# First batch of a mixer block: shift and scale on 128 partitions straight from a matmul, and fills, bias splits and lows moved behind its norms

## The chip, the core and the metric

One core of a Trainium2 chip runs the whole program. The metric is the device time of one execution in microseconds (us). The kernel before takes 2008.95 us, the median of three executions (2008.63 to 2011.93).

## What is computed

The input `x` has 16 sequences (batches) of 512 tokens with 256 features. A small product gives six rows of 256 numbers for each sequence (shift, scale and gate of two halves):

```python
mod = (_silu(L0_c) @ L0_wmod).reshape(L0_c.shape[0], 6, 1, -1)
sa, ca, ga, sb, cb, gb = (mod[:, 0], ..., mod[:, 5])
ga = (2 * (ga >= 0) - 1) * jnp.maximum(jnp.abs(ga), 0.25)
h = _layernorm(x, axis=-1) * (1 + ca) + sa
x = x + ga * _L0_attn_ref(h, ...)      # layernorm(h), windowed attention, gate, scan, MLP
h = _layernorm(x, axis=-1) * (1 + cb) + sb
x = x + gb * _L0_ffn_ref(h, ...)       # 8 experts, the two best of each token
```

Inside `_L0_attn_ref`, `h` is normalized once more, projected to queries, keys, values, a gate and the drive of a scan, and attention runs over windows of 64 tokens. So ahead of the first projection of a sequence stand two layer norms in a row, with the shift and the scale between them.

## The kernel before, in words

The program has stages that follow each other behind barriers: `mixer` (attention, scan and gate, until some 810 us), `mlp` with the choice of experts, a plan, and the experts. The change touches `mixer` alone, and in it almost only what happens before and in batch 0.

`mixer` writes one instruction stream for each engine by hand. Engines meet at semaphores (`wait_ge`, `then_inc`), and the order on an engine is the order of the code. A batch is the body of a loop; batch 0 and the last are written out, the others are a hardware loop.

- **TensorE (PE)**: `modulation` multiplies SiLU(c) (16 columns, one for each sequence) by `wmod` into three PSUM banks of 16 rows x 512. `transpose_x(0)` turns the normalized tokens, `project_keys(0)` makes the keys; then in the body come queries, drive and values, and eight windows with the steps `s` = 0 to 10 (`scores_by_query`, `scores_by_key`, `values`). `scores_by_query` of window `s` waits for the maximum of the window before (`maxed`).
- **VectorE (DVE)**: for batch 0 the whole first norm (`moments`, `aggregate`, `refine`, `normalize_first`, lines 989 to 994), then `first_modulation` (a copy of 16 x 512 and `raise_scale`, 1 + scale), two `low_part` (the low float16 halves of weights), `add_drive`, then scale and shift (line 1004), the second norm (1006 to 1010), `split_x` (float16 low part of the tokens), and `low_keys`. In the body of batch 0 it makes the low parts of the queries (line 925), normalizes the next batch (`layer_norms`, part 2), makes three more low parts and `negate` ahead of step 0, and runs `other_modulation` (nine small operations on 16 partitions) in step 3. A step's maximum is line 937.
- **ScalarE (ACT)**: the high parts of the weights (`high_part`), `affine` (gain and bias on the turned tokens), copies of queries and values (`V`).
- **GpSimd (POOL)**: `constants` fills masks and buffers, the zeros of `Kz` (line 382) and `V` (line 387) among them; `split_rows` splits three bias rows into three bfloat16 parts (lines 323, 326); `blanks` fills zeros for the outputs. In the loop it makes the inverse root of the next batch (lines 101 to 104, twelve small operations) and its scale and shift (`modulate`).
- **SyncE (SP)** issues the loads and stores in code order. In batch 0, shift and scale go the long way: DVE copies 16 rows to SBUF, SP stores them to DRAM (`store_shift_and_scale`), waits, and loads the row of batch 0 repeated on 128 partitions (`load_modulation(0)`) into `shsc`:

```python
start.store_shift_and_scale(sp)
sp.wait_ge(start.mod_out.sem, 16)
load_modulation(0)
sp.wait_ge(s_norm0.sem, 4)
sp.wait_ge(s_h.sem, 2)
load(1)
start.copy_constants(sp)
body(0, True)
```

`body(0)` of SP spreads the low and high keys into `Kz` (line 533, waits for `k_lo`, which `low_keys` raises), stores the bias rows, keeps `h`, and stores the remaining rows of the modulation (`store_rest`), which waits for the last operation of `other_modulation`; the blanks and the loads of batch 2 stand behind that.

## Time and profile before

| what | us |
|---|---|
| device time, median of three (lowest, highest) | 2008.95 (2008.63, 2011.93) |
| device time of the profiled execution | 2012.55 |
| its span in the profile | 2010.8 |
| batch 0 of the mixer ready for its first window's maximum | 58.84 |
| the same of batch 1, of batch 2 | 113.14, 160.39 |
| end of the mixer | about 810 |

All rows come from the one profiled execution. Its device time is 1.75 us over its span, and 3.60 us over the median of the runs. Times in the timeline count from the start of the span. The span is cut here at the start: the question is what each engine does until about 115 us, and what the later stages do with a batch 0 that is ready at another time.

### The profile page before, as it was taken

The page shows a single profiled execution, that of the slowest core. Times are in us where ns is not written, and L with a number is a line of the kernel's source. Part 1 is how long each engine was busy: PE and PEld are TensorE (multiplying, and loading weights), DVE is VectorE, ACT ScalarE, POOL GpSimd, SP SyncE. Part 2 cuts the span into 40 slices and gives each one's busy share as a digit, 9 for nine tenths or more (in the row PEclk, how much of TensorE's full clock was granted, in tenths as well). Part 3 has the DMA queues.
Part 4 walks back from the last instruction along what each step waited for, and adds up shares of the span by engine and source line. Part 5 has one row for each costly group of instructions (what it writes and reads, how often), then busy time and mean ns, then how long its engine had stood idle before and what let it go on. Part 6 is the DMA issues. An engine that isn't in the chain of part 4 may idle for free. (4 is left out here: it accounts for less than half of the span.)

```text
span 2010.8 us, 65948 instructions
## 1 busy us (share of the span) xinstructions
PE 1771.6 (88%) x23596; PEld 1382.0 (69%) x23597; DVE 1438.2 (72%) x3305; ACT 974.9 (48%) x1750; POOL 1066.1 (53%) x1262
## 2 busy tenths in 40 slices
PE   3899999999999999698888988806999999999997
PEld 1666777777777777465565665605888888888886
DVE  5877878878878886498888888732666666666665
ACT  2344444444444444355545545304565655556564
POOL 5333334433333333257767677643666666666664
PEclk6999999999999999799988988857999999999998
DMA  4222222222222211244524434303554445454453
GB/s 147 65 70 72 71 71 60 60 62 66 64 63 62 64 53 45 87 142 137 151 93 136 130 110 138 92 11 92 95 95 89 89 92 92 93 91 88 91 94 56
DMA packets 157181, 174.94 MB, mean 87 GB/s; under 512 B 36676, under 2 KB 137735, under 8 KB 156864
## 3 DMA queue, kind: packets, MB, share of 16 engines
q1 hardware_dynamic: 102784, 96.91, 16.9%
q0 software_dynamic: 36352, 56.78, 15.1%
q10 hardware_dynamic: 17856, 18.37, 2.6%
q8 instruction: 163, 2.67, 0.6%
q14 instruction: 26, 0.21, 0.0%
HBM read 109.40 MB, written 53.99 MB: 81 GB/s over the span
## 5 line engine op out<-in xcount | busy, mean ns | idle before, releaser
L1924 POOL DMA_INDIRECT out<-experts_y,experts_entry x144 | 235.6, 1636 | 190.4 <-DVE experts_y L1900 163.3
L1865 DVE TENSOR_SCALAR experts_v<-experts_v 128x512 f32<-128x512 f32 x144 | 74.2, 516 | 219.8 <-ACT experts_v L1839 215.0
L828 ACT ACTIVATE mixer_prob<-mixer_sc 128x1024 f32<-128x1024 f32 x128 | 131.1, 1024 | 182.6 <-PE mixer_sc L682 182.6
L1839 ACT ACTIVATE experts_g<-experts_pg,x_b 128x256 f32<-128x256 f32 x288 | 120.7, 470 | 181.9 <-PE experts_pv L131 180.7
L1914 POOL DMA_INDIRECT experts_rows<-scratch_xs,experts_entry x144 | 172.7, 1199 | 59.2 <-issue 42.7
L937 DVE TENSOR_REDUCE w_mx<-mixer_sc 128x8 bf16<-128x1024 f32 x128 | 156.5, 1222 | 28.4 <-PE mixer_sc L656 28.4
L129 PE MATMUL experts_pg<-experts_xT,x_w 128*128 128x256 f16 x576 | 158.1, 275 | 11.4 <-issue 7.6
L1539 POOL DMA_INDIRECT scratch_queue<-mlp_entry,mlp_slot x128 | 133.7, 1044 | 51.0 <-issue 38.5
L129 PE MATMUL experts_py<-x_w,experts_hh 128*128 x576 | 157.8, 274 | 2.0 <-DVE experts_hl L1877 2.0
L131 PE MATMUL experts_py<-x_w,experts_hl 128*128 x576 | 157.8, 274 | 0.0
L130 PE MATMUL experts_py<-x_w,experts_hh 128*128 x576 | 157.8, 274 | 0.0
L131 PE MATMUL experts_pg<-experts_xT,x_w 128*128 128x256 f16 x576 | 157.6, 274 | 0.0
L130 PE MATMUL experts_pg<-experts_xT,x_w 128*128 128x256 f16 x576 | 157.6, 274 | 0.0
L129 PE MATMUL experts_pv<-experts_xT,x_w 128*128 128x256 f16 x576 | 157.3, 273 | 0.0
L130 PE MATMUL experts_pv<-experts_xT,x_w 128*128 128x256 f16 x576 | 157.3, 273 | 0.0
L131 PE MATMUL experts_pv<-experts_xT,x_w 128*128 128x256 f16 x576 | 157.2, 273 | 0.0
L1048 POOL TENSOR_TENSOR mixer_oTl<-mixer_on,mixer_oTh 128x128 f16<-128x128 f32 x128 | 54.8, 433 | 190.3 <-ACT mixer_oTh L838 186.7
L129 PE MATMUL mlp_po<-w_w_hi,mlp_hidh 128*128 128x256 f16 x512 | 145.4, 284 | 0.6 <-issue 0.5
L130 PE MATMUL mlp_po<-w_w_lo,mlp_hidh 128*128 128x256 f16 x512 | 144.8, 283 | 0.0
L131 PE MATMUL mlp_po<-w_w_hi,mlp_hidl 128*128 128x256 f16 x512 | 144.0, 281 | 0.0
L682 PE MATMUL mixer_sc<-mixer_Qh,w_Kz 64*128 64x128 f16 x2048 | 128.4, 216 | 0.0
L1550 POOL TENSOR_TENSOR mlp_xb<-mlp_xb,mlp_ga 128x256 f32<-128x256 f32 x64 | 68.8, 1075 | 101.5 <-DVE mlp_xb L1480 101.3
(372 smaller groups left out, 5769.4 us busy)
## 6 DMA issues: line engine op xcount, KB each, us to landing
mixer_x<-in_x SPq DMA_DIRECT2D x64, 128.0 KB, 2.9
w_Kz<-mixer_Kt SPq DMA_DIRECT2D x64, 128.0 KB, 2.6
mixer_hres<-mixer_h SPq DMA_DIRECT2D x16, 512.0 KB, 4.3
scratch_xs<-scratch_mod SPq DMA_DIRECT2D x64, 128.0 KB, 3.5
scratch_x<-mixer_x SPq DMA_DIRECT2D x16, 512.0 KB, 2.9
mlp_xa<-scratch_x SPq DMA_DIRECT2D x16, 512.0 KB, 4.2
mlp_stage<-in_x_w SPq DMA_DIRECT2D x16, 512.0 KB, 4.2
mlp_xb<-scratch_x SPq DMA_DIRECT2D x16, 512.0 KB
```

The costliest lines, as they stand in the source:

```text
L129: pe.matmul(out, lhs[0], rhs[0], start=start, stop=False)
L130: pe.matmul(out, lhs[0], rhs[1], start=False, stop=False)
L131: return pe.matmul(out, lhs[1], rhs[0], start=False, stop=stop)
L682: last = pe.matmul(sc[:, 2 + h, at:at + P], Kz[half_rows(h), j, i, c, keys], queries(q, h, c, n), start=False, stop=(c + j == 2 and i == 1))
L828: act.activation(prob[:, n % 2, :].rearrange("p (c j) -> p c j", c=2), sc[:, 2:4, :], ACT.Exp, scale=SCALE).then_inc(exped.sem, 1)
L937: dve.tensor_reduce(mx[:, s % 2, :].rearrange("p (h r) -> p h r", h=2)[:, :, 0:4], sc[:, 0:2, :].rearrange("p h (j k) -> p h j k", j=4), A ...
L1539: pool.indirect_dma_start(out=scratch["queue"], out_offset=bass.IndirectOffsetOnAxis(ap=slot[:, 2 * t + k:2 * t + k + 1], axis=0), in_=ent ...
L1550: pool.tensor_tensor(xb[:, t, :], xb[:, t, :], ga[:, 0, :], ALU.mult).then_inc(x2_gated.sem, 1)
L1839: act.activation(dst[:, q, f * ROWS:(f + 1) * ROWS], bank[:, q, f * ROWS:(f + 1) * ROWS], fn, bias=x["b1"][:, bass.ds(e, 1), bias + 2 * q ...
L1865: dve.tensor_scalar(v[:, q, :], v[:, q, :], -8.0, 10.0, ALU.max, ALU.min).then_inc(v_cut.sem, 1)
L1914: pool.indirect_dma_start(out=rows[:, s, t, :], out_offset=None, in_=scratch["xs"], in_offset=bass.IndirectOffsetOnAxis(ap=entry[:, s, t, ...
L1924: pool.indirect_dma_start(out=out, out_offset=bass.IndirectOffsetOnAxis(ap=entry[:, s, t, 0:1].bitcast(I32), axis=0), in_=y[:, s % 2, t, : ...
```

## The change

It does these things.

1. TensorE first multiplies SiLU(c) of sequence 0, one column repeated 128 times as the stationary operand, by the first 512 columns of `wmod`. The result (`row0`, a bank of `pj` that is free then) has shift and scale of batch 0 in every one of 128 partitions. DVE reads them there: `(1 + scale) * nrm` in one operation of each tile, then `+ shift`. Store, wait and load of `shsc` for batch 0 are gone.
2. On DVE, `first_modulation` and the low parts 0 and 1 go behind the second norm; `other_modulation` goes from step 3 of batch 0 to between `split_x(0)` and `low_keys(0)`; low parts 3 to 5 and `negate` go ahead of the normalization of batch 1.
3. On POOL, the fills of `Kz` and `V` and the bias split wait for the second norm (`s_norm1`), in the order `Kz`, split, `V`, blanks. ACT waits for the fill of `V` before its first copy into it, SP for that of `Kz`.
4. On SP, the first tile of `x` is loaded in two halves (so that the semaphore's count stays), and the loads of batch 1 and the copies of constants go ahead of the store of shift and scale.

```diff
@@ Startup
-        self.din, ..., self.n_rows, self.pm = din, w, scratch, out, n_rows, banks
+        self.din, ..., self.n_rows = din, w, scratch, out, n_rows
+        *self.pm, self.row0 = banks
@@ copy_constants
-        sp.wait_ge(self.bparts.sem, 1)
+        sp.wait_ge(self.made.sem, 2)
@@ modulation (PE)
         pe.wait_ge(self.silu_c.sem, 2)
+        pe.wait_ge(self.mod_in[0].sem, 16)
+        for k in range(KD):
+            last = pe.matmul(self.row0, self.sc[:, k, 0:1].to_broadcast([P, P]), self.wmod[:, k, 0:512],
+                             start=(k == 0), stop=(k == KD - 1))
+        last.then_inc(self.mod_mm.sem, 1)
         for n in range(3):
@@ constants (POOL)
-        step(pool.memset(self.w["Kz"][:].bitcast(F32), 0.0))
...
-        step(pool.memset(self.w["V"][:], 0.0))
         pool.sem_inc(self.made.sem, 1)
+
+    def spaces(self, pool):
+        pool.memset(self.w["Kz"][:].bitcast(F32), 0.0).then_inc(self.made.sem, 1)
+        self.split_rows(pool)
+        pool.memset(self.w["V"][:], 0.0).then_inc(self.made.sem, 1)
@@ SP, before the loop
-            load_x(0)
+            for part in (slice(0, P // 2), slice(P // 2, P)):
+                sp.dma_start(x[part, 0, :], din["x"][0, part, :]).then_inc(x_in.sem, 16)
+            for t in range(1, TT):
+                load_tile(0, t)
...
+            sp.wait_ge(s_norm0.sem, 4)
+            load_x(1)
+            start.copy_constants(sp)
             start.store_shift_and_scale(sp)
             sp.wait_ge(start.mod_out.sem, 16)
-            load_modulation(0)
-            sp.wait_ge(s_norm0.sem, 4)
-            sp.wait_ge(s_h.sem, 2)
-            load(1)
-            start.copy_constants(sp)
+            load_modulation(1)
             body(0, True)
@@ SP body, batch 0:  + wait start.made >= 3      @@ ACT body, batch 0, ahead of V:  + wait start.made >= 4
@@ DVE, body of batch 0
+                if isinstance(b, int) and b == 0:
+                    for j in range(3, 6):
+                        start.low_part(dve, j, start.low)
+                    start.negate(dve)
                 if not last:
                     layer_norms(dve, b + 1, 2)
                 for s in steps:
-                    if isinstance(b, int) and b == 0 and s == 0:
-                        for j in range(3, 6):
-                            start.low_part(dve, j, start.low)
-                        start.negate(dve)
...
-                    if isinstance(b, int) and b == 0 and s == 3:
-                        start.other_modulation(dve)
@@ DVE, before the loop
-            dve.wait_ge(x_in.sem, 16 * TT)
+            dve.wait_ge(x_in.sem, 16 * TT + 16)
...
             normalize_first(x, s_norm0)
-            start.first_modulation(dve)
-            start.low_part(dve, 0, start.low)
-            start.low_part(dve, 1, start.low)
             start.add_drive(dve)
+            dve.wait_ge(start.mod_mm.sem, 1)
             dve.wait_ge(s_norm0.sem, 4)
-            dve.wait_ge(x_in.sem, 16 * TT + 16)
-            for n, (i, op) in enumerate(((1, ALU.mult), (0, ALU.add))):
-                src = nrm if i == 1 else h
-                for t in range(TT):
-                    dve.tensor_tensor(h[:, t, :], src[:, t, :], shsc[:, i, :], op).then_inc(h_first.sem, 1)
-                dve.wait_ge(h_first.sem, 4 * n + 4)
+            for t in range(TT):
+                dve.scalar_tensor_tensor(out=h[:, t, :], in0=start.row0[:, D:], scalar=1.0, in1=nrm[:, t, :],
+                                         op0=ALU.add, op1=ALU.mult).then_inc(h_first.sem, 1)
+            dve.wait_ge(h_first.sem, 4)
+            for t in range(TT):
+                dve.tensor_tensor(h[:, t, :], h[:, t, :], start.row0[:, 0:D], ALU.add).then_inc(h_first.sem, 1)
...
             normalize_first(h, s_norm1)
+            start.low_part(dve, 0, start.low)
+            start.low_part(dve, 1, start.low)
+            start.low_part(dve, 2, start.low)
             start.parity(dve)
-            start.low_part(dve, 2, start.low)
+            start.first_modulation(dve)
             start.copy_modulation(dve, 1)
             start.copy_modulation(dve, 2)
             split_x(0)
+            start.other_modulation(dve)
             low_keys(0)
@@ POOL, before the loop
             start.constants(pool)
-            start.split_rows(pool)
+            pool.wait_ge(s_norm1.sem, 4)
+            start.spaces(pool)
             start.blanks(pool)
```

The first place is DVE between the two norms of batch 0. Before (`setup_stage`, `_lo`: weights and their low halves; `setup_mod`: the 16 rows; `mixer_shsc`: shift and scale from DRAM):

```order
L985 TENSOR_SCALAR mixer_nrm<-mixer_x,mixer_mv,mixer_rs 128x256 x3
L277 COPY setup_mod<-mixer_pm 16x512 [waits setup_mod_mm]
L282 TENSOR_SCALAR setup_mod<-setup_mod 16x256 [waits setup_mod_sb]
L257 TENSOR_TENSOR w_qk_lo<-setup_stage,w_qk_hi 128x1024 [waits setup_high]
L257 TENSOR_TENSOR w_v_lo<-setup_stage,w_v_hi 128x512 [waits setup_high]
L308 TENSOR_TENSOR setup_stage<-setup_stage,setup_added 128x256 [waits setup_job_in2]
L1004 TENSOR_TENSOR mixer_h<-mixer_nrm,mixer_shsc 128x256 [waits mixer_x_in,mixer_s_norm0]
```

And in the changed kernel (its own line numbers; `mixer_pj` is the bank with `row0`):

```order
L994 TENSOR_SCALAR mixer_nrm<-mixer_x,mixer_mv,mixer_rs 128x256 x3
L314 TENSOR_TENSOR setup_stage<-setup_stage,setup_added 128x256 [waits setup_job_in2]
L1008 SCALAR_TENSOR_TENSOR mixer_h<-mixer_pj,mixer_nrm 128x256 [waits mixer_s_norm0,setup_mod_mm]
L1008 SCALAR_TENSOR_TENSOR mixer_h<-mixer_pj,mixer_nrm 128x256 x3
L1012 TENSOR_TENSOR mixer_h<-mixer_h,mixer_pj 128x256 [waits mixer_h_first]
```

Four operations and the wait for the load of `shsc` left this place. The second place is DVE behind the second norm, up to the low keys, in the changed kernel (before, the second row, the fourth and fifth copies and `parity` alone stood ahead of `w_xTl`, and nothing between it and `mixer_Kt`):

```order
L258 TENSOR_TENSOR w_qk_lo<-setup_stage,w_qk_hi 128x1024 [waits setup_high]
L258 TENSOR_TENSOR w_v_lo<-setup_stage,w_v_hi 128x512 [waits setup_high]
L258 TENSOR_TENSOR w_drive_lo<-setup_stage,w_drive_hi 128x256 [waits setup_high]
...
L288 TENSOR_SCALAR setup_mod<-setup_mod 16x256 [waits setup_mod_sb]
...
L909 TENSOR_TENSOR w_xTl<-mixer_xTf,w_xTh 128x512 [waits mixer_xT_hi] x2
L293 TENSOR_SCALAR setup_sgn<-setup_mod 16x256 [waits setup_mod_sb]
L294 TENSOR_SCALAR setup_neg<-setup_mod 16x256
L296 SCALAR_TENSOR_TENSOR setup_mod<-setup_neg,setup_mod 16x256 [waits setup_mod_sb]
L299 SCALAR_TENSOR_TENSOR setup_mod<-setup_sgn,setup_mod 16x256 [waits setup_mod_sb]
...
L926 TENSOR_TENSOR mixer_Kt<-mixer_sc,mixer_Kt 128x512 [waits mixer_k_hi] x2
```

The nine operations of `other_modulation` now stand ahead of the low keys. The third place is POOL in the changed kernel, between the small constants and the loop:

```order
L391 MEMSET w_halfone 128x16 [waits setup_filled] x2
L395 MEMSET w_Kz 128x2304 [waits setup_filled,mixer_s_norm1]
L329 CAST setup_parts<-setup_brow 1x3x256 [waits setup_b_in]
L332 TENSOR_TENSOR setup_brow<-setup_brow,setup_parts 1x768 [waits setup_bparts]
L329 CAST setup_parts<-setup_brow 1x3x256 [waits setup_bparts]
L332 TENSOR_TENSOR setup_brow<-setup_brow,setup_parts 1x768 [waits setup_bparts]
L329 CAST setup_parts<-setup_brow 1x3x256 [waits setup_bparts]
L397 MEMSET w_V 128x4096 [waits setup_bparts]
```

All of this ran before the second norm, and now runs after it, beside the rows of the second place.

## Rows read from the trace of the kernel before

**Rows 1.** Windows: busy us by engine, clock, DMA; the mixer's steady part

```profile
160.00:700.00 540.00, 515.66 (x10482) 385.96 (x10481) 433.62 (x902) 242.63 (x386) 209.34 (x447) 1.00 0.23 63
```

**Rows 2.** Timeline of DVE, 13 to 36 us: start, duration, line, operation, [idle before]

```profile
13.68 0.16 DVE L977 SCALAR_TENSOR_TENSOR mixer_rs<-mixer_nt,mixer_rs 128x4 f32<-128x4 f32 x1
13.88 2.81 DVE L985 TENSOR_SCALAR mixer_nrm<-mixer_x,mixer_mv,mixer_rs 128x256 f32<-128x256 f32 x4
16.61 0.67 DVE L277 COPY setup_mod<-mixer_pm 16x512 f32<-16x512 f32 x1
17.32 3.13 DVE L282 TENSOR_SCALAR setup_mod<-setup_mod 16x256 f32<-16x256 f32 x1
20.38 1.20 DVE L257 TENSOR_TENSOR w_qk_lo<-setup_stage,w_qk_hi 128x1024 f16<-128x1024 f32 x1
...
25.78 3.49 DVE L1004 TENSOR_TENSOR mixer_h<-mixer_nrm,mixer_shsc 128x256 f32<-128x256 f32 x4 [3.27 <-DMA mixer_shsc<-scratch_mod]
29.31 1.43 DVE L1004 TENSOR_TENSOR mixer_h<-mixer_h,mixer_shsc 128x256 f32<-128x256 f32 x4
...
35.33 1.38 DVE L985 TENSOR_SCALAR mixer_nrm<-mixer_h,mixer_mv,mixer_rs 128x256 f32<-128x256 f32 x4
```

**Rows 3.** Timeline of POOL, 13 to 32 us

```profile
13.49 2.02 POOL L382 MEMSET w_Kz<- 128x2304 f32 x1
...
16.80 3.51 POOL L387 MEMSET w_V<- 128x4096 f32 x1
20.48 2.72 POOL L323 CAST setup_parts<-setup_brow 1x768 bf16<-1x768 f32 x1 [0.17 <-POOL w_V L387]
23.28 1.63 POOL L326 TENSOR_TENSOR setup_brow<-setup_brow,setup_parts 1x768 f32<-1x768 f32 x1
24.97 0.81 POOL L323 CAST setup_parts<-setup_brow 1x768 bf16<-1x768 f32 x1
...
31.06 0.82 POOL L394 IOTA setup_blank<- 128x768 int32 x1
```

**Rows 4.** Timeline of DVE, 40 to 60 us: from the token split to the first maximum

```profile
40.11 1.29 DVE L898 TENSOR_TENSOR w_xTl<-mixer_xTf,w_xTh 128x512 f16<-128x512 f32 x2 [1.80 <-ACT w_xTh L795]
...
47.48 0.69 DVE L915 TENSOR_TENSOR mixer_Kt<-mixer_sc,mixer_Kt 128x512 f16<-128x512 f32 x1 [1.81 <-ACT mixer_Kt L800]
...
55.61 1.38 DVE L870 TENSOR_SCALAR mixer_nrm<-mixer_x,mixer_mv,mixer_rs 128x256 f32<-128x256 f32 x4 [2.36 <-POOL mixer_rs L104]
...
58.84 1.22 DVE L937 TENSOR_REDUCE w_mx<-mixer_sc 128x8 bf16<-128x1024 f32 x1
```

**Rows 5.** Timeline of DVE: maxima of windows 3 to 5 of batches 0 and 1

```profile
70.32 1.22 DVE L937 TENSOR_REDUCE w_mx<-mixer_sc 128x8 bf16<-128x1024 f32 x1 [0.18 <-PE mixer_sc L656]
...
74.14 0.41 DVE L293 SCALAR_TENSOR_TENSOR setup_mod<-setup_sgn,setup_mod 16x256 f32<-16x256 f32 x1
...
76.69 1.21 DVE L937 TENSOR_REDUCE w_mx<-mixer_sc 128x8 bf16<-128x1024 f32 x1
...
81.40 1.22 DVE L937 TENSOR_REDUCE w_mx<-mixer_sc 128x8 bf16<-128x1024 f32 x1 [0.69 <-PE mixer_sc L656]
...
104.44 1.41 DVE L858 BATCH_NORM_STATS2 mixer_stats<-mixer_x 128x6 f32<-128x256 f32 x4 [0.57 <-DMA mixer_shsc<-scratch_mod]
...
122.96 1.22 DVE L937 TENSOR_REDUCE w_mx<-mixer_sc 128x8 bf16<-128x1024 f32 x1 [0.18 <-PE mixer_sc L656]
...
126.35 1.21 DVE L937 TENSOR_REDUCE w_mx<-mixer_sc 128x8 bf16<-128x1024 f32 x1
...
129.57 1.22 DVE L937 TENSOR_REDUCE w_mx<-mixer_sc 128x8 bf16<-128x1024 f32 x1 [0.35 <-PE mixer_sc L656]
```

**Rows 6.** Timeline of SP's queue: the four loads of batch 0

```profile
0.81 1.83 SPq L518 DMA_DIRECT2D mixer_x<-in_x  x4
```

**Rows 7.** Timeline of PE: the first product of the modulation

```profile
6.60 3.27 PE L264 MATMUL mixer_pm<-setup_wmod,setup_sc 128*16 128x512 f32 x4 [6.60 <-DMA setup_wmod<-in_wmod]
```

**Rows 8.** Page, part 2: granted TensorE clock in tenths, 40 slices of the span

```profile
PEclk6999999999999999799988988857999999999998
```

More of the change, by code:

```diff
@@ L139, in __init__ @@
     def __init__(self, nc, ctx, din, w, scratch, out, n_rows, banks):
-        self.din, self.w, self.scratch, self.out, self.n_rows, self.pm = din, w, scratch, out, n_rows, banks
+        self.din, self.w, self.scratch, self.out, self.n_rows = din, w, scratch, out, n_rows
+        *self.pm, self.row0 = banks
         self.NB = din["cT"].shape[2]
@@ L227, in copy_constants @@
     def copy_constants(self, sp):
-        sp.wait_ge(self.bparts.sem, 1)
+        sp.wait_ge(self.made.sem, 2)
         for name in ("twoI", "maskq", "pick"):
-            sp.dma_start(self.w[name][WIN:P], self.w[name][0:WIN]).then_inc(self.b_in.sem, 16)
+            sp.dma_start(self.w[name][WIN:P], self.w[name][0:WIN]).then_inc(self.c_in.sem, 16)
     def store_blanks(self, sp):
@@ L275, in copy_modulation @@
     def copy_modulation(self, dve, n):
-        dve.wait_ge(self.mod_mm.sem, n + 1)
+        dve.wait_ge(self.mod_mm.sem, n + 2)
         dve.tensor_copy(self.mod[:, n * 512:(n + 1) * 512], self.pm[n][0:self.NB, :]).then_inc(self.mod_sb.sem, 1)
@@ L494, in mixer @@
         root_first = m.counter("root_first")
-        start = Startup(nc, ctx, din, w, scratch, out, NB * L, [pm[:], pv[:], sc[:, 3, :]])
+        start = Startup(nc, ctx, din, w, scratch, out, NB * L, [pm[:], pv[:], sc[:, 3, :], pj[:, 0, :]])
         block = ctx.enter_context(nc.Block(no_gpsimd_drain=True))
@@ L512, in _ @@
         def _(sp):
-            def load(b):
-                load_x(b)
-                load_modulation(b)
             def load_tile(b, t):
@@ L529, in body @@
             def body(b, more):
+                if isinstance(b, int) and b == 0:
+                    sp.wait_ge(start.made.sem, 3)
                 sp.wait_ge(k_lo.sem, k_lo.at(b, 2))
@@ L741, in body @@
                     if s == 0:
-                        made_once(b, (start.b_in, 96))
+                        made_once(b, (start.c_in, 64))
                         pe.wait_ge(k_spread.sem, k_spread.at(b, 64))
@@ L817, in body @@
                 act.activation(drv[:], drive_bank, ACT.Identity, bias=w["bu"][:, 0:1]).then_inc(drive_sb.sem, 1)
+                if isinstance(b, int) and b == 0:
+                    act.wait_ge(start.made.sem, 4)
                 for u in range(4):
@@ L927, in body @@
                                                  op0=ALU.mult, op1=ALU.subtract).then_inc(q_lo.sem, 1)
+                if isinstance(b, int) and b == 0:
+                    for j in range(3, 6):
+                        start.low_part(dve, j, start.low)
+                    start.negate(dve)
                 if not last:
```

1 line of the change is left out of this document (added).

## The prediction

> **What bounds the kernel now.** I read the windows first. In the mixer's steady part TensorE is busy 515.66 of 540 us at full clock [rows 1]: once the batches run, nothing in this change is in their way, and a later stage starts when the mixer ends. So a gain has to come from the time before batch 0 runs, or from what batch 0 does differently from batch 1. The timelines of DVE and POOL show the first. DVE works through one chain that everything waits for: first norm, 13.88 to 16.69 its last step; 16 rows copied and raised; two low parts; then 3.27 us idle until shift and scale are back from DRAM at 25.78; scale and shift until 30.74; the second norm until 36.71 [rows 2]. From there the split of the tokens ends at 41.40, the low keys at 48.17, and the first window's maximum starts at 58.84 [rows 4]. The timeline of DVE in the loop shows the second: batch 0 takes 6.37 us from the maximum of window 3 to that of window 4, batch 1 takes 3.39; from 4 to 5 it is 4.71 and 3.22 [rows 5].
>
> The reader should also see that DVE and POOL hold each other up. The fill of Kz runs 13.49 to 15.51, that of V 16.80 to 20.31 [rows 3]. The four normalizations took 2.81 us beside the first and 1.38 without a neighbour; raising the scale, 16 x 256, took 3.13 us and ended just after the fill of V [rows 2]. In the other direction POOL's cast took 2.72 us beside DVE's low parts, and 0.81 later [rows 3].
>
> **Up to the second norm.** Two issues for one put all loads behind by a quarter of 1.83 us, 0.45 [rows 6]; I take 0.4 for the chain's start. The added product comes ahead of the others on TensorE; the first one today takes 3.27 us from 6.60 [rows 7], so `row0` is there at about 10, six us before it is read, and 3.3 us more delay for the 16 rows falls on nobody, since DVE reads them after the second norm. The normalization then runs from 14.3. The fill of Kz is no longer beside it, only POOL's small fills: 1.38 plus 0.4, done at 16.1. The drive's sum comes next, about 0.4: its weights are in by then as they were before. The copy (0.67), the raise (3.13), two low parts (1.20, and 0.67 for half the size) and the wait (3.27) are gone [rows 2]. Scale and shift now read PSUM with one operand. The trace of before has no such row; the four operations took 1.43 alone and 3.49 when POOL was at its bias split [rows 2]. Nothing of POOL runs now, so 1.43 is nearest, twice, and 3.49 is the upper end. That gives 16.5, then 19.4. The second norm takes the 5.97 us from 30.74 to 36.71 as before and ends at 25.4, not 36.71: **11.3 us earlier**.
>
> **From the second norm to the low keys.** Here most is given back. Before, the split ended 4.69 us after the norm, with 1.80 us of DVE idle ahead of it [rows 4]. Now three low parts, parity, three copies and the raise stand ahead, which by 1.20, 0.67 and some 0.4, three times 0.67, and about 0.3 and 0.15 for the small ones, less the overlaps between neighbours, make 4.3 us, so DVE is ready for the split at +4.3, not +3.4. POOL wakes at the same moment: fill of Kz to +2.1, cast 0.81, product 1.63, cast, product, cast [rows 3].
>
> Which of these hold DVE up? The trace shows an operation of DVE with two inputs in SBUF run in 0.16 us at 13.68, in the middle of the fill of Kz [rows 2, 3], while one-input operations of the norm and of the raise waited to its end. So I let the low parts pass beside the fill, but not beside casts and products, and the one-input operations wait for all of POOL's. This is also what the Trainium skill says (SBUF — State Buffer, Who interferes with whom): a DVE instruction with two SBUF inputs contends only with a GpSimd instruction that reads SBUF, and one in a 2-port mode contends with any, the later one waiting for the whole of the earlier one. By that rule the fill of Kz costs nothing, and without it 2.0 us more.
>
> Laid side by side: raise waits a little for the first cast, the first product ends at about +4.9 and holds the split's first half, a cast may hold the second: the split ends at +6.6, at 32.0. Without any blocking it would be +5.6.
>
> Then the modulation's nine operations, 3.0 us when alone, from 71.54 (end of the maximum) to 74.55 [rows 5]. They would hide: the low keys end 6.77 us after the split anyway, since TensorE and ACT need that long [rows 4]. But the second product, the last cast and then the fill of V stand beside them. Two operations pass, the third and fourth wait for product and cast, and the fifth has one input and finds the fill of V, started at about +10.1 and 3.51 long [rows 3], as the raise did before. It goes on at +13.7, two more meet the fills of the blanks, and the last ends near +16.2. The low keys follow: +17.2, or 42.6, against 48.17. **5.6 us of the 11.3 are left.** The ends are +12.4 (nothing blocked) and +21.
>
> **From the low keys to the first maximum**, 10.67 us before [rows 4]. Spread and bias stores on SP keep their distance to the low keys. The reload of shift and scale for batch 1 now waits for the raise, about +3.5, and needs the 5.3 us from 20.45 to 25.78 [rows 2]: it is in near 34, well before 42.6. Low parts 3 to 5 and the negation, about 2 us, move into the 2.36 us for which DVE waits for POOL's root [rows 4]. But POOL's twelve small operations read SBUF, and its cast at 20.48 waited until three low parts in a row were through [rows 3]. I expect the root about 1.7 us later and take a gain of 0.3, between 0 and 2.0. POOL itself is free: fills and splits sum to some 15 us plus its own waits (from the end of V's fill, 20.31, to the end of the last row, 31.88, it took 11.6 [rows 3]; the fills of Kz and V come to that, less what it waited), so it ends near 42.9, and the root is asked for near 45. Maximum at 52.9, **5.9 us earlier**.
>
> **In batch 0.** Without the nine operations in step 3, windows 3 to 5 should run as in batch 1: 6.37 - 3.39 = 3.0 and 4.71 - 3.22 = 1.5 [rows 5], together **4.5 us**. I cost the second part fully, because the queue it comes from is TensorE's, held up by the first. SP no longer waits for them before the blanks and the loads of batch 2, so the wait of 0.57 us at 104.44 [rows 5] goes: **0.6 us**.
>
> **Sum.** 5.9 + 4.5 + 0.6 = 11.0 us. The profiled execution took 2012.55 us and would take 2001.5; it stood 3.6 us over the median. Against the median of 2008.95 this gives 1997.95, so **1998.0 us**. A difference of 0.2%, 4 us, is about what a measurement of this kernel can tell from none.
>
> **Rivals.**
> A, *the engines don't meet*: POOL's and DVE's operations fall between each other, the modulation hides under TensorE's keys. Low keys at +12.4 give 37.8, 10.4 us earlier; low parts 3 to 5 fully in the wait for the root, 2.0 more; with 5.1 in the loop 17.5 us, 1991.5. For it: the product at 23.28 and the cast at 24.97 ran at their own speed. Against: the 3.13 us of the raise. Chance 0.22.
> B, *they meet more than I think*: two-input operations wait for fills too, or each contest goes to POOL. The low parts wait 2.0 us for Kz and the modulation's later operations for the blanks, another 2: 7 us gained, 2002. The same time comes out if only windows 3 and 4 of batch 0 keep their length for another reason (11.0 less 4.5). For it: the first group of scale operations lost 2.06 us. Against: the 0.16 us row. Chance 0.20.
> C, *the early start is not passed on*: batch 0 waits for something that didn't move, above all ACT's copies to V behind the fill, or POOL's root if its fills end after 50. Then up to 2 us of the loop stay, 2007. ACT copies values only behind its keys and queries; the fill of V would have to end well after the low keys at 42.6, and I have it at 39. Chance 0.05.
> D, *slower*: the granted clock. Nine slices between the 17th and the 28th of the page have digits from 5 to 8, all others 9 but the first and the last [rows 8]; a stage that starts 11 us earlier may meet other dips. A slice is 50.3 us; at nine tenths busy, falling from 0.9 to 0.7 costs 50.3 x 0.9 x (0.9/0.7 - 1) = 13 us. From one such slice on the gain is gone, two give 1998 + 26 = 2024. Nothing in the rows says that the dips hang on the start. Chance 0.03.
>
> **Numbers.** Forecast 0.50, A 0.22, B 0.20, C 0.05, D 0.03. The range takes in the forecast, most of A and B: 1992.0 to 2002.5. It covers the bounds of the root (2.0), of the split (1.0 to 3) and of the low keys (+12.4 to +21). Faster by over 0.2% is forecast, A and B, 0.92; within it C, 0.05; slower D, 0.03.
>
> **What would show it.** In the changed profile: no idle of DVE before the scale operations, four of them in about 1.4 us; second norm ending at 25.4; the fill of V over a one-input operation of the modulation that takes 3 us instead of the 0.33 that is the mean of the nine; low keys ending near 42.6; first maximum near 52.9; 3.4 and 3.2 us from window 3 to 4 and 4 to 5; batch 1's first maximum at 102. Low keys before 39 would speak for A, after 45 for B. If the maximum of batch 1 is 11 us earlier and the end of the span is not, the clock or a later stage took it, and my claim that a shift is passed on is wrong.

## The result and the profile after

The changed kernel takes 2002.1 us, the median of five runs (2000.59 to 2004.32); the kernel before took 2010.73 in the same set (2008.63 to 2011.93). The ratio is 0.996, with a 95% interval from 0.9945 to 0.9974, so 8.6 us are gained, where 11.0 were forecast. The profiled execution of the change took 2004.32 us (span 2002.6) against 2012.55 (2010.8): 8.2 us.

The timeline of DVE around the two norms, in the changed kernel:

```profile
9.81 1.41 DVE L869 BATCH_NORM_STATS2 mixer_stats<-mixer_x 128x6 f32<-128x256 f32 x4 [4.94 <-DMA mixer_x<-in_x]
...
14.46 1.38 DVE L994 TENSOR_SCALAR mixer_nrm<-mixer_x,mixer_mv,mixer_rs 128x256 f32<-128x256 f32 x4
15.76 0.42 DVE L314 TENSOR_TENSOR setup_stage<-setup_stage,setup_added 128x256 f32<-128x256 f32 x1
16.09 1.41 DVE L1008 SCALAR_TENSOR_TENSOR mixer_h<-mixer_pj,mixer_nrm 128x256 f32<-128x256 f32 x4
17.54 1.41 DVE L1012 TENSOR_TENSOR mixer_h<-mixer_h,mixer_pj 128x256 f32<-128x256 f32 x4
...
23.54 1.38 DVE L994 TENSOR_SCALAR mixer_nrm<-mixer_h,mixer_mv,mixer_rs 128x256 f32<-128x256 f32 x4
24.84 1.22 DVE L258 TENSOR_TENSOR w_qk_lo<-setup_stage,w_qk_hi 128x1024 f16<-128x1024 f32 x1
25.97 0.68 DVE L258 TENSOR_TENSOR w_v_lo<-setup_stage,w_v_hi 128x512 f16<-128x512 f32 x1
...
29.09 2.17 DVE L909 TENSOR_TENSOR w_xTl<-mixer_xTf,w_xTh 128x512 f16<-128x512 f32 x2
31.18 1.72 DVE L293 TENSOR_SCALAR setup_sgn<-setup_mod 16x256 f32<-16x256 f32 x1
...
33.13 0.92 DVE L296 SCALAR_TENSOR_TENSOR setup_mod<-setup_neg,setup_mod 16x256 f32<-16x256 f32 x1
34.09 0.41 DVE L299 SCALAR_TENSOR_TENSOR setup_mod<-setup_sgn,setup_mod 16x256 f32<-16x256 f32 x1
34.54 2.95 DVE L288 TENSOR_SCALAR setup_mod<-setup_mod 16x256 f32<-16x256 f32 x1
...
40.81 1.27 DVE L926 TENSOR_TENSOR mixer_Kt<-mixer_sc,mixer_Kt 128x512 f16<-128x512 f32 x2
...
50.05 1.38 DVE L881 TENSOR_SCALAR mixer_nrm<-mixer_x,mixer_mv,mixer_rs 128x256 f32<-128x256 f32 x4 [0.96 <-POOL mixer_rs L104]
51.35 1.22 DVE L948 TENSOR_REDUCE w_mx<-mixer_sc 128x8 bf16<-128x1024 f32 x1
```

And POOL beside it:

```profile
24.98 2.02 POOL L395 MEMSET w_Kz<- 128x2304 f32 x1 [10.68 <-DVE mixer_nrm L994]
26.95 0.81 POOL L329 CAST setup_parts<-setup_brow 1x768 bf16<-1x768 f32 x1
27.85 1.63 POOL L332 TENSOR_TENSOR setup_brow<-setup_brow,setup_parts 1x768 f32<-1x768 f32 x1
...
33.84 3.51 POOL L397 MEMSET w_V<- 128x4096 f32 x1
```

DVE has no idle ahead of scale and shift, each of which takes 1.41 us. The second norm ends at 24.92, not 36.71 [rows 2]. The low parts at 24.84 and 25.97 pass beside the fill of `Kz` (the second starts 1 us into it) in 1.22 and 0.68 us, their times alone, while the one-input operation at 34.54 takes 2.95 us instead of 0.28 and ends just behind the fill of `V`. The low keys end at 42.08, not 48.17, and the first maximum starts at 51.35, not 58.84 [rows 4]: **7.5 us earlier**.

The maxima of windows 3 to 5 in batch 0, then the first of batch 1:

```profile
61.20 1.23 DVE L948 TENSOR_REDUCE w_mx<-mixer_sc 128x8 bf16<-128x1024 f32 x1 [0.18 <-PE mixer_sc L665]
64.56 1.21 DVE L948 TENSOR_REDUCE w_mx<-mixer_sc 128x8 bf16<-128x1024 f32 x1
67.78 1.23 DVE L948 TENSOR_REDUCE w_mx<-mixer_sc 128x8 bf16<-128x1024 f32 x1 [0.35 <-PE mixer_sc L665]
...
99.03 1.22 DVE L948 TENSOR_REDUCE w_mx<-mixer_sc 128x8 bf16<-128x1024 f32 x1
```

The distances are 3.36 and 3.22, where 6.37 and 4.71 stood [rows 5]. Batch 1 starts at 99.03 and not at 113.14: **14.1 us earlier**, 3 more than forecast. From there more than this surplus is lost. The windows from batch 1's first maximum to batch 15's, of before and of the change:

```profile
113.14:774.35 661.21, 632.07 (x12734) 472.52 (x12732) 527.70 (x1092) 298.29 (x476) 251.38 (x534) 1.00 0.22 63
```

```profile
99.03:767.44 668.41, 634.93 (x12734) 473.07 (x12732) 528.95 (x1093) 298.31 (x476) 250.54 (x534) 1.00 0.23 62
```

The first columns are the window, its length and TensorE's busy time. The same 14 batches, with the same 12734 matmuls at full clock, took 7.2 us longer. The lead of 14.1 is 6.9 at batch 15. What follows takes 1236.4 us before (2010.8 less 774.35) and 1235.2 after. This rest varies by itself: it took from 1230.2 to 1236.4 us in 15 of the 16 profiles below, whose later stages are the same. So the profiles show no loss in the later stages, and a single span does not tell differences of a few us. The waits of TensorE in the same two windows, again of before and of the change, tell where it goes (us in all, times, longest):

```profile
PE mixer_sc L670 <- DVE w_shift L956: 14.0, 28, 0.7
PE mixer_pm L766 <- DVE w_mx L937: 7.4, 14, 0.9
PE mixer_pj L129 <- issue: 7.1, 13, 0.8
PE mixer_pv L704 <- issue: 0.6, 2, 0.3
```

```profile
PE mixer_sc L679 <- DVE w_shift L965: 13.7, 28, 0.7
PE mixer_pj L129 <- issue: 10.0, 13, 2.1
PE mixer_pm L775 <- DVE w_mx L948: 6.4, 12, 0.9
PE mixer_pj L707 <- issue: 1.3, 3, 0.5
PE mixer_pv L713 <- issue: 1.1, 4, 0.4
```

No wait for another engine grew by more than 0.2 us. What grew is "issue", time in which TensorE had work and waited for nothing that the profile shows: 7.7 us before, 12.4 after, and at a line where before had none (707, the products with V); TensorE's busy time grew by 2.9.

### The profile page after: what moved, and what is told of

Same layout as the page of the kernel before. It is cut to its first block and busy times, and to the rows that moved or that the text cites. A ratio compares the mean times of both kernels' runs of the same rounds, so it can differ in the third digit from the quotient of the medians.

```text
span 2002.6 us, 65957 instructions
## 1 busy us (share of the span) xinstructions
PE 1774.1 (89%) x23600; PEld 1383.1 (69%) x23601; DVE 1439.2 (72%) x3305; ACT 973.2 (49%) x1750; POOL 1068.5 (53%) x1262
## 5 line engine op out<-in xcount | busy, mean ns | idle before, releaser
L1552 POOL DMA_INDIRECT scratch_queue<-mlp_entry,mlp_slot x128 | 139.9, 1093 | 53.4 <-issue 38.3
L1852 ACT ACTIVATE experts_v<-experts_pv,x_b 128x256 f32<-128x256 f32 x288 | 120.8, 479 | 0.0
```

The costliest lines, as they stand in the source:

```text
L1552: pool.indirect_dma_start(out=scratch["queue"], out_offset=bass.IndirectOffsetOnAxis(ap=slot[:, 2 * t + k:2 * t + k + 1], axis=0), in_=ent ...
L1852: act.activation(dst[:, q, f * ROWS:(f + 1) * ROWS], bank[:, q, f * ROWS:(f + 1) * ROWS], fn, bias=x["b1"][:, bass.ds(e, 1), bias + 2 * q ...
```

## The experiments

Two theories stood against each other for the loss. **S**: the number of TensorE instructions ahead of the loop decides where its instruction stream is cut into the pieces in which it is fetched, and the added product moved these cuts to worse places. **T**: the loss comes with the earlier start or the new order, or varies from run to run (the first expectations call this N). Other runs take the change apart. "m0" and "m1" are the starts of the first maximum of batches 0 and 1, "1 to 15" the time between those of batches 1 and 15, all from the profiled execution; "TensorE" is the change in matmul records against the kernel before, from part 1 of the pages. The ratio is against runs of the kernel before on the same chip, whose median was from 2008.16 to 2011.97 us in the sets.

| kernel | median, ratio [95%] | m0 | m1 | 1 to 15 | TensorE |
|---|---|---|---|---|---|
| before | - | 58.84 | 113.14 | 661.2 | 0 |
| changed | 2002.1, 0.9960 [0.9945, 0.9974] | 51.35 | 99.03 | 668.4 | +4 |
| before again | 2010.1 (one run) | 58.50 | 112.72 | 662.1 | 0 |
| changed again | 1999.71, 0.9954 [0.9941, 0.9968] | 51.42 | 99.70 | 665.7 | +4 |
| before, product | 2012.41, 1.0012 [1.0003, 1.0021] | 57.93 | 111.90 | 666.2 | +4 |
| changed, product twice | 1998.07, 0.9945 [0.9932, 0.9959] | 51.42 | 99.75 | 664.6 | +8 |
| changed, modulation in step 3 | 2002.86, 0.9967 [0.9955, 0.9979] | 48.10 | 102.40 | 663.4 | +4 |
| before, modulation early | 2004.07, 0.9976 [0.9966, 0.9985] | 59.02 | 108.75 | 661.1 | 0 |
| changed, fills first | 2002.06, 0.9966 [0.9955, 0.9978] | 53.78 | 103.40 | 664.1 | +4 |
| changed, modulation in pieces | 1997.93, 0.9946 [0.9933, 0.9958] | 47.56 | 99.14 | 665.2 | +4 |
| changed, count as before | 1998.73, 0.9929 [0.9915, 0.9942] | 51.42 | 99.00 | 659.9 | 0 |
| changed, 123 small products | 1996.88, 0.9928 [0.9914, 0.9941] | 51.41 | 99.21 | 663.1 | +127 |
| changed, 60 small products | 2001.66, 0.9946 [0.9932, 0.9959] | 52.71 | 102.43 | 668.6 | +64 |
| before, 62 small products | 2014.13, 1.0024 [1.0016, 1.0033] | 57.92 | 111.94 | 667.0 | +62 |
| before, 128 small products | 2009.04, 1.0000 [0.9991, 1.0009] | 57.71 | 113.23 | 662.0 | +128 |
| changed, pieces, 123 products | 1993.86, 0.9925 [0.9912, 0.9938] | 47.81 | 99.46 | 661.5 | +127 |

**The changed kernel once more**, no edit.

> The changed kernel once more, unchanged. In its first profile the maximum of batch 1 starts 14.1 us earlier than before, and that of batch 15 only 6.9 us earlier; the 7.2 us were lost batch by batch, mostly between the last maximum of a batch and its low keys, where TensorE stands idle with nothing to wait for (12.4 us of such gaps against 7.7). Theory S (the place of TensorE's instructions in memory changed, and with it how well they are fetched): the profile shows the same, 6 to 8 us lost over batches 1 to 14 and over 11 us of such gaps, and 8 to 9 us under before. Theory N (chance of one execution): the loss differs by several us, and most executions are 11 to 14 us under before.

The loss is there again, but smaller than S expected: 665.7, against 661.2, with "issue" gaps of 8.9 us, not over 11. Of the 2.7 us between the two executions, 1.9 lie in one batch, number 6: it took 49.79 us in the first (337.56 to 387.35), where the longest gap of 2.1 us is, and 47.91 here. The kernel before once more gave 662.1:

> The kernel before once more, for a second profile. From the first maximum of batch 1 to that of batch 15 it took 661.2 us in its first profile, and 663.4 to 668.4 in four profiles of kernels with the added product. Theory S (the added instructions of TensorE make its later ones arrive worse): 661 to 662 again. Theory N (it varies by itself from one execution to the next): anything up to 668.

**The product alone, in the kernel before**: computed into a free bank, and nobody reads it.

```diff
+        pe.wait_ge(self.mod_in[0].sem, 16)
+        for k in range(KD):
+            pe.matmul(self.row0, self.sc[:, k, 0:1].to_broadcast([P, P]), self.wmod[:, k, 0:512], ...)
         for n in range(3):
```

> The kernel before with the added product of the change on TensorE, whose result nobody reads; everything else as before. Theory S: the early part stays as it was (first maximum at 58.8), but the batches lengthen as in the changed kernel, together 3 to 7 us slower than before. Theory N, or a theory by which the loss comes from the earlier start: no difference, within 2 us.

Batches 1 to 15 take 666.2 us in a kernel that starts and orders everything as before, 4.0 to 4.9 us more than its two profiles, and the end is 2.4 us later than before's, with an interval (0.6 to 4.2) that leaves zero out. The waits of TensorE in this stretch have the changed kernel's pattern, the gap ahead of the products with V:

```profile
PE mixer_pj L129 <- issue: 5.7, 13, 0.8
PE mixer_pj L703 <- issue: 2.1, 6, 1.0
PE mixer_pv L709 <- issue: 1.8, 2, 1.5
```

The two longest of these gaps, 1.5 and 1.0 us, fall in one batch, which took 50.04 us. The run speaks for S, and against T's earlier start.

**The product twice** in the changed kernel (the loop over `k` once more, into the last bank):

> The changed kernel with the product made a second time into a bank that is overwritten later: the same number of instructions shifted once more on TensorE. Nothing of it is on the path (TensorE is idle from 16 to 25 us). Theory S: the gaps change their size, by several us in either direction against the changed kernel. Otherwise: the same time as the changed kernel within 1.5 us.

664.6, and the gaps lie elsewhere again, 13.7 us in all, 11.3 of them ahead of the projections (line 129). More instructions are not simply more loss.

**The modulation back in step 3** of batch 0 in the changed kernel:

```diff
             split_x(0)
-            start.other_modulation(dve)
             low_keys(0)
@@ step loop of the body
+                    if isinstance(b, int) and b == 0 and s == 3:
+                        start.other_modulation(dve)
```

> The changed kernel with the nine operations of other_modulation back in step 3 of batch 0. Low keys no longer wait for them: they end at about 37.6 instead of 42.1, 4.5 us earlier. By my account step 3 then takes 3.0 us more and the step behind it 1.5, so that batch 1's first maximum is within 1 us of the changed kernel's (99.0). A rival account, by which the low keys are not what the first maximum waits for, has it 3 to 4.5 us later.

The low keys then start at 35.36, and m0 is 3.3 us earlier than in the change, but steps 3 and 4 take 6.37 and 4.54 us again, and batch 1 is 2.7 to 3.4 us later than in the two executions of the change. I had expected it within 1 us; the rival, 3 to 4.5 us later, was nearer, but not for its reason, since the first maximum did start earlier. So the early place of the nine operations costs 3.3 us in front and pays 6.6 from m0 to m1: 4.3 in steps 3 and 4, and 1.6 in the first two steps, which take 4.92 and 3.72 us here and 3.67 and 3.35 in the change (below).

**The modulation early, in the kernel before**, and nothing else (the same move in the other kernel):

> The kernel before with one edit: other_modulation between split_x and low_keys instead of in step 3. There its nine operations take 3.0 us while DVE waits 3.6 us for the keys, and POOL is idle, so nothing meets. By my account the low keys and the first maximum stay (58.8), step 3 and the one behind lose 4.5 us and the wait for batch 2's loads 0.6: 5.1 us faster. The rival, that TensorE's queue makes up for most of the delay in step 3 later in the batch: 3.0 us or less.

Here the nine operations fit into DVE's wait for the keys without a delay, 41.48 to 44.57 (the first and the last):

```profile
41.48 0.28 DVE L287 TENSOR_SCALAR setup_sgn<-setup_mod 16x256 f32<-16x256 f32 x1
...
44.16 0.41 DVE L293 SCALAR_TENSOR_TENSOR setup_mod<-setup_sgn,setup_mod 16x256 f32<-16x256 f32 x1
```

The gain is 4.8 us by the ratio (0.24%), and at batch 1 it is 4.0 to 4.4. The forecast had 5.1 for this part. With no instruction added on TensorE, batches 1 to 15 take 661.1, though batch 1 starts 4 us earlier. That too speaks against T's earlier start.

**Fills first**: the fills of `Kz` and `V` go back ahead of the norm in the changed kernel.

```diff
@@ constants (POOL)
+        pool.memset(self.w["Kz"][:].bitcast(F32), 0.0).then_inc(self.made.sem, 1)
+        pool.memset(self.w["V"][:], 0.0).then_inc(self.made.sem, 1)
@@ spaces (POOL)
-        pool.memset(self.w["Kz"][:].bitcast(F32), 0.0).then_inc(self.made.sem, 1)
         self.split_rows(pool)
-        pool.memset(self.w["V"][:], 0.0).then_inc(self.made.sem, 1)
```

> The changed kernel with the fills of Kz and V back among the constants, and only the bias split behind the norm. The fills then run 14.3 to 20 and meet the first normalization and one-input operations of the second norm, which costs up to 2 us there. The fifth operation of other_modulation no longer waits 3 us for the fill of V: low keys end 3 to 4 us sooner after the second norm. My account: net 1 to 2.5 us faster at the first maximum of batch 0 (near 49.5), and the same at the end within what the low TensorE clock of the first step takes back (up to 1.5). A rival, that the fills cost the norms more than they cost behind them: 1 to 3 us slower.

My expectation for the norm was too low. The normalization on DVE, the same four operations one by one (shortest, median and longest in ns, start of the first and of the last), and the fills beside it on POOL:

```profile
14.50 6.40 DVE L994 TENSOR_SCALAR mixer_nrm<-mixer_x,mixer_mv,mixer_rs 128x256 f32<-128x256 f32 x4
```

```profile
L994 DVE TENSOR_SCALAR mixer_nrm<-mixer_x,mixer_mv,mixer_rs x4: 395/1282/3673, 14.5 to 20.5; 128x256 f32<-128x256 f32 x4
```

```profile
14.50 2.02 POOL L393 MEMSET w_Kz<- 128x2304 f32 x1 [0.15 <-POOL w_halfone L391]
16.46 3.65 POOL L394 MEMSET w_V<- 128x4096 f32 x1
```

Four operations of one input take 6.40 us instead of 1.38: they meet both fills, not one. The longest of the four took 3.67 us, the length of the second fill, and the last started at 20.5, behind it. Half of the 5.0 us come back behind: the modulation's fifth operation takes 1.72 us instead of 2.95, since it meets a blank and not the fill of `V`, and the seventh 0.27 instead of 1.54. m0 is 2.4 later and m1 3.7 to 4.4, because the first step takes 5.19 us again, where the change had 3.67; the granted clock was 0.80 from 57 to 62. So the new place of the fills is worth some 4 us at batch 1; in the ratios, with batches 1 to 15 at 664.1, 1 to 2 us of it are seen.

**The modulation in pieces**: gate one in step 1, scale and gate two in step 2.

```diff
-            start.other_modulation(dve)
             low_keys(0)
@@ step loop
+                    if isinstance(b, int) and b == 0 and s in (1, 2):
+                        start.other_modulation(dve, s)
@@ other_modulation(dve, part)
+        if part == 1:
             self.floor_gate(dve, 0, 4)
+        if part == 2:
             self.raise_scale(dve, 1, 8)
             self.floor_gate(dve, 1, 9)
```

> The changed kernel with other_modulation cut in two: four operations in step 1 and five in step 2 of batch 0, where DVE waits 1.5 and 0.4 us for TensorE. Low keys end near 37.6 and the first maximum starts at 48.1, as with all nine in step 3. There the first step took 1.25 us more at a low TensorE clock, and steps 3 and 4 4.3 more. If cutting hides half of the nine, batch 1's maximum starts at 99 to 100.5, and the time equals the changed kernel's within 1.5 us; if it hides nothing, at 102.4 as with step 3, 3 us slower.

m0 is 3.8 us earlier than in the change, but the steps with the operations take 5.56 and 4.19 us, where the change had 3.35 and 2.83, and one operation of 16 x 256 takes 2.46 us beside POOL's scale and shift of batch 1:

```profile
53.68 2.46 DVE L296 SCALAR_TENSOR_TENSOR setup_mod<-setup_neg,setup_mod 16x256 f32<-16x256 f32 x1
```

At batch 1 nothing of it is left, 99.14.

**Count as before**: the changed kernel with as many TensorE instructions as before.

```diff
@@ modulation (PE)
-        for n in range(3):
+        for n in range(2):
...
@@ copy_modulation (DVE): the third block is copied from the bank of the second
...
```

> The changed kernel without the product of the third block of the 16 rows (scale and gate of the second half are copied from the second block, so the later half computes with other numbers); TensorE so has as many instructions ahead of its loop as before the change. Theory S: batches 1 to 15 take 661 to 662.5 us as in three profiles of kernels without the added product, not 663.4 to 668.4 as in six with it, no gaps inside the windows' products, and the whole is 3 to 5 us faster than the changed kernel. Otherwise: 664 to 668 and the changed kernel's time.

The front is the change's (m1 99.00), and batches 1 to 15 take 659.9, like before's. The ratio is 0.9929, where the change had 0.9954 and 0.9960: 0.71%, or 14 us, so that the lead of 14.1 arrives. Only the mixer can be compared strictly: the kernel leaves out a product, its later half computes with other numbers, and the rest behind batch 15 took 1239.6 us, 3.2 more than in any other profile. The gaps at the products with V are almost gone:

```profile
PE mixer_pj L129 <- issue: 6.3, 13, 0.8
PE mixer_pj L711 <- issue: 0.4, 2, 0.3
```

**Small products as padding** in the changed kernel: 123 of them, and 60, of 16 x 16, whose results nobody reads.

```diff
@@ modulation (PE), at the end
+        pe.wait_ge(self.made.sem, 1)
+        for _ in range(123):
+            pe.matmul(self.spare[0:16, 0:16], self.w["identh"][:, 0:16], self.w["identh"][:, 0:16], ...)
```

> The changed kernel with 123 tiny products (16 x 16) behind the modulation's, into a bank nobody needs then, while TensorE is idle: with the added product 256 instructions more than before, the size of one packet of the instruction queue (2.67 MB in 163 packets, 64 bytes each instruction by estimate). If what counts is where packets begin in the loop: batches 1 to 15 at 661 to 662.5 us again. If it is the number of instructions, or the product itself: 664 or more. The transposes may start up to 1 us later.

> The same with 60 tiny products, about half a packet of shift. If the place of the packets counts, batches 1 to 15 take another time than with 123, in either direction; if only the number, one between the changed kernel and 123.

A product of TensorE is two instructions, the load of the weights and the matmul. With the 123, the whole program has 66203 instructions, 255 more than before; batches 1 to 15 take 663.1, between the two forecasts, and the ratio is 0.9928. With 60, and 129 more instructions than before, they take 668.6, not between the changed kernel (668.4 and 665.7) and that with 123, which speaks against the number alone. There the front is later too, m0 by 1.3 and m1 by 3.4 us; whether that also comes from the place, no run tells.

**The same in the kernel before**, with 62 and with 128 small products: 66072 and 66204 instructions, 124 and 256 more.

> Kernel before with 62 products of 16 x 16 added on TensorE behind the modulation (an unused bank, results not read), some 124 TensorE instructions more. It shares no other edit with the changed kernel. Theory S (how many TensorE instructions stand ahead of the loop sets how often its instruction stream runs dry in the loop): batches 1 to 15 take 665 us or more instead of 661 to 662, with gaps of TensorE named issue at another line or with a larger sum than before's 6.1 to 7.7, and the median is over the kernel before by 3 to 7 us, though the first maxima of batches 0 and 1 stay at 58 to 59 and 112 to 113. Rival T (the loss of 2 to 7 us belongs to the changed kernel's earlier start or to its other order, and the padded copies of it differ by chance): batches 1 to 15 at 661 to 662, median within 1 us of the kernel before.

> As the last, with 128 products, some 256 TensorE instructions more than before. If the place where the stream is cut repeats with its packets of about 16 KB (256 instructions of 64 bytes), theory S expects the times of the kernel before: batches 1 to 15 at 661 to 662.5, the median within 1.5 us of the kernel before. If only more instructions mean more loss, it is at least as slow as the one with 62 products. Rival T: the same as the kernel before too; it is told from S by the run with 62.

This decides. With 62 products batches 1 to 15 take 667.0 and the kernel is 0.24% slower (0.16 to 0.33%); with 128, twice the added work, it is the kernel before again: 662.0, ratio 1.0000. The windows of these two, the stretch between the maxima of batches 1 and 15:

```profile
111.94:778.95 667.01, 635.80 (x12734) 471.98 (x12732) 528.13 (x1092) 297.59 (x476) 251.49 (x534) 1.00 0.23 62
```

```profile
113.23:775.18 661.95, 631.93 (x12734) 471.69 (x12732) 527.66 (x1093) 298.54 (x476) 251.32 (x534) 1.00 0.22 63
```

TensorE is busy 635.80 and 631.93 us with the same 12734 matmuls; the changed kernel with 60 products has 636.38 there. Busy time is the time that the overlapping matmuls cover together. Here the loss is not in the "issue" gaps, as S had expected: they sum to 6.4 us with 62 and 6.9 with 128. Of the 5.1 us, 3.9 are covered time and 1.3 the wait of line 771 for DVE's maximum. What grows most in the run with 62 against that with 128, in the groups of instructions, are the scores:

```profile
L683 PE MATMUL mixer_sc<-w_shift,w_pick 64*128 64x128 bf16 x896 | 100.9, 216 | 0.8 <-issue 0.7
```

```profile
L683 PE MATMUL mixer_sc<-w_shift,w_pick 64*128 64x128 bf16 x896 | 98.3, 216 | 0.0
```

The mean of one is 216 ns in both. So a matmul did not get longer; the same 896 overlap less.

The period of 256 instructions fits the Trainium skill (Advanced Engine Details and Errata, ISA Cache), by which a line of the instruction cache is 16 KB, or 256 instructions; the pages of before and after count 163 and 165 packets of instructions with 2.67 and 2.70 MB, 16.4 KB for each. The loop does fetch: 124 of these packets fall into the 14 batches of before, some nine a batch. But their number does not tell fast from slow: it is 125 with 62 products and 124 with 128, and 124 in the second execution of the change; the product twice, with 137, took 664.6 us, less than either execution of the change. If anything of the fetch differs, it is when it comes. And the period rests on two places, no addition and some 256 instructions; a run with some 380, which would be slow if the place repeats, was not made.

**Pieces and 123 products together**:

> The changed kernel with the modulation's operations in steps 1 and 2 of batch 0, and 123 products of 16 x 16 on TensorE as in the padded copy of the changed kernel. Theory S: batches 1 to 15 near 663 instead of 665.2, the first maximum of batch 1 at 99.1 as without the products, so 1996 us at a kernel before of 2011, a ratio of 0.9925 to 0.9935. Rival T: the ratio of the one without products, 0.9946, or whatever the execution gives.

1993.86 us against 2008.54, a ratio of 0.9925 (0.9912 to 0.9938): 14.7 us less than the kernel before, with batches 1 to 15 at 661.5. Its interval overlaps that of the change with 123 products alone, so which of the two is best stays open; the interval of each lies below that of the changed kernel (0.9945 to 0.9974), and no higher than that of its repeat, which begins at 0.9941.

## Why the prediction was right in front and wrong behind

**Up to the second norm**: 24.92 against 25.4. One term was too small: I put the split load at 0.4 us, and it costs 1.24. The two halves take 1.24 us to issue and the other three tiles 1.79, so the last issue ends at 3.87, not at 2.64 [rows 6], and statistics start at 9.81, not 8.57:

```profile
0.81 1.24 SPq L569 DMA_DIRECT2D mixer_x<-in_x  x2
2.08 1.79 SPq L523 DMA_DIRECT2D mixer_x<-in_x  x3
```

Against it, the chain from there to the normalization took 4.65 us instead of 5.31, and the normalization 1.38 without a fill beside it, where I had 1.8. Scale and shift read PSUM at 1.41 for four, the lower end of the range that I took. The added product takes 3.75 us on TensorE and delays nobody there, as said.

**To the low keys**: 42.08 against 42.6. An operation with two inputs in SBUF passes beside a fill (24.84, 25.97), a `TENSOR_SCALAR` with one waits for it to the end (34.54). The Trainium skill's rule (SBUF — State Buffer, Who interferes with whom), that a DVE operation with two SBUF inputs contends only with a GpSimd one that reads SBUF, agrees with the rows of the low parts, and with the split at 29.09, which took 2.17 us beside POOL's cast and product and 1.29 before [rows 4]. That the sum is so near is in part luck: the fill of `V` started 8.9 us behind the norm, not 10.1, and the four operations behind the fifth, which met the zeros and blanks, took 3.4 us, not 2.5. The price of the nine operations there, 3.3 us, is measured by putting them back; rival A is out, and so is B.

**To the first maximum**: 9.27 us, not the 10.37 that I had (10.67 less 0.3). The root on POOL waits little for the low parts: its twelve operations take 5.3 us (44.61 to 49.93), where they took 4.8, not the 1.7 more that I had. DVE is idle 0.96 us for it, where it was 2.36 [rows 4]. That is 1.1 of the 1.6 us by which m0 is better than forecast; the norm gave the rest.

**In batch 0**: 4.5 us for steps 3 and 4, as forecast: 3.01 and 1.49. The kernel before with the early modulation gained 4.8 us of the 5.1 forecast for the loop. I had not seen another gain of 1.5 us: the first step, 58.84 to 64.03 before, 51.35 to 55.02 after. Before, TensorE had run out of work and stood 3.37 us, and then worked at a granted clock of 0.66 in the mean, part at 1.2 GHz (matmuls of 0.42 us) and part at 2.4 GHz (0.27). Two rows of before:

```profile
60.43 0.27 PE L131 MATMUL mixer_pj<-w_g_hi,w_xTl 128*128 128x256 f16 x1
...
61.51 0.42 PE L130 MATMUL mixer_pj<-w_g_lo,w_xTh 128*128 128x256 f16 x1
```

The windows of before, then of the change (the last three columns are the granted clock, DMA share, GB/s):

```profile
55.00:60.00 5.00, 1.75 (x22) 1.25 (x18) 4.35 (x10) 1.00 (x2) 0.32 (x2) 1.00 0.27 105
60.00:65.00 5.00, 4.88 (x59) 3.40 (x59) 4.46 (x4) 0.60 (x1) 4.53 (x2) 0.66 0.00 0
```

```profile
42.00:47.00 5.00, 1.11 (x6) 0.83 (x7) 4.75 (x16) 0.15 (x1) 1.08 (x6) 0.90 0.46 107
47.00:52.00 5.00, 5.00 (x41) 3.69 (x40) 4.00 (x11) 1.17 (x2) 1.82 (x7) 0.76 0.03 4
```

After the change the idle stretch (4.42 us, to 45.89) and the low clock (0.76) lie at 42 to 52, on the products of the values, and DVE has no idle for TensorE ahead of m0. Sum at batch 1: 7.5 + 4.5 + 1.5, and 0.6 for the second step and the wait for the load, 14.1.

**The step that failed** is the first: "once the batches run, nothing in this change is in their way", and with it "a shift is passed on". I costed the added product by its 3.3 us on TensorE and by nothing else. Its eight instructions ahead of the loop cost up to 7 us inside it: batches 1 to 15 took 663.4 to 668.4 us in the profiles with them, 659.9 to 662.1 in those with before's count. That instructions ahead of the loop do this is shown: by the product alone in the kernel before (+2.4 us by the ratio, +4.0 to 4.9 in batches 1 to 15), by the changed kernel with before's count (659.9), and by the kernel before with other products (+5.6 by the medians at 124 instructions more, +0.5 at 256). My own sign, "the clock or a later stage took it", named the wrong place: the batches themselves did. Kernels whose count is that of before, or some 256 over it, take 659.9 to 663.1 for batches 1 to 15, all others 663.4 to 668.6; the two groups touch, so one execution doesn't tell a kernel's group, but the 12 runs with 62 and the 11 with 128 products do. The clock was no cause: it is 1.00 in both stretches.

So the median of 2002.1 came 4.1 over the forecast, though the lead at batch 1 was 3.1 better. Of the 4.1, 1.8 are the kernel before, which ran at 2010.73 beside it and not at 2008.95; against that the gain is 8.6 where 11.0 was forecast. That the time still lies in the stated range, 1992.0 to 2002.5, is luck: a front that was 3.1 us too good and a loop that lost 7.2 offset each other in part. One count in rival D was wrong too, eight slices with digits from 5 to 8 and not nine [rows 8]; nothing hangs on it.

Shown is that the number of TensorE's instructions ahead of the loop moves the loop's time, and not in proportion. That the fetch of instructions in pieces does it is argued from the 256 instructions and from the gaps without a releaser; no row shows a fetch holding up a matmul, and the count of packets does not follow the time. Open is also why one batch of one execution takes 2 us more than the same batch of another.

## What to carry to other kernels

A chain's start is predicted well from the rows of the chain, if each neighbouring operation is checked for whether it can run beside the other engine's; but a lead is the end's gain only if the loop behind takes the same time, so compare one long stretch of equal work first. An instruction added ahead of a loop moves the whole loop in the instruction stream: when a loop on the bounding engine has changed by a per cent and its "issue" lines have moved, pad the stream by some 128 and by some 256 instructions before looking for a cause among the waits, and compare medians, since one profile can hold a batch that is 2 us longer by itself. And an operation moved into a gap should be priced with what the other engine will run there then, not with what runs there now.

## What the runs showed of the hardware

- 62 small products ahead of a loop cost 5.6 us by the medians, and in the profiled execution 4.9 to 5.8 (against the two profiles of before) inside 14 batches that they don't touch; 128 of them cost 0.5.
- With 62 and with 128 small products, 896 score matmuls took 216 ns each in the mean, but covered 100.9 and 98.3 us.
- Four one-input operations of 128 x 256 took 6.40 us beside two fills of 2.02 and 3.65 us, and 1.38 alone; the longest of them took 3.67.
- With the fills first, POOL's cast of 1 x 768 took 2.68 us where it started beside three low parts of DVE, as before [rows 3]; in the changed kernel, behind them, 0.81.
- A load of 128 partitions issued as two of 64 took 1.24 us on the queue for the pair; with it the last tile's issue ended 1.23 us later, and what waits for the four tiles started 1.24 later.
